# One layer on one core: experts' matmuls half a slot behind the turns, outputs copied by VectorE, and one bank moved from scores to side work

### Which function is being tuned?

```python
h = W[ids]                                              # (4, 512, 256)
h = h + local_attention(layernorm(h)) @ Wo + bo         # windows of 128, each sees itself and the one before
z = layernorm(h)
q, k, v = split(z @ W_qkv + b_qkv)                      # 16 heads of 16
attn_out = softmax(q @ k.T / sqrt(16)) @ v              # full, no mask
gate = softmax(z @ W_gate + b_gate)                     # 8 experts
combine = gate where it is among the token's top 2, else 0
expert_out = z @ W_experts[e] + b_experts[e]            # for each expert e
h = h + attn_out + sum_e combine[e] * expert_out[e]
```

### What was edited?

The jobs "ex" of a pair move from two to three half slots after its "xs", so that the two kinds alternate between the halves of a slot. The copies of the experts' outputs from PSUM (`keep_outputs`) move from ScalarE to VectorE, in the half slot after the matmuls; their ring grows from two to four buffers, and they are stored two half slots later. Experts begin four half slots earlier in stages 5 and 6, and the combines two to three half slots earlier. In stages 5 and 6 the third bank of scores serves side jobs: scores use two banks there, side jobs three, and each user waits for the last user of the bank that it is given. From stage 6 on, VectorE normalises a turned output in the same half slot where few jobs stand ahead of it, rather than in the next.

```diff
+SWING, SWING_STAGES = 2, (5, 6)
@@
-    5: (("full", 2, -26), ("route", 0, -16), ("full", 3, -5), ("route", 1, 17), ("experts", 0, 22)),
-    6: (("route", 1, -15), ("experts", 0, -10), ("experts", 1, 14), ("combine", 0, 18), ("combine", 1, 26)),
-    7: (("experts", 1, -18), ("combine", 0, -14), ("combine", 1, -6), ("combine", 2, 10), ("combine", 3, 18)),
+    5: (("full", 2, -26), ("route", 0, -16), ("full", 3, -5), ("route", 1, 17), ("experts", 0, 18)),
+    6: (("route", 1, -15), ("experts", 0, -14), ("experts", 1, 10), ("combine", 0, 16), ("combine", 1, 24)),
+    7: (("experts", 1, -22), ("combine", 0, -16), ("combine", 1, -8), ("combine", 2, 7), ("combine", 3, 15)),
@@
-W_RING, X_RING, Y_RING = 6, 3, 2
-LOAD_STEP, W_STEP, KEEP_STEP, STORE_STEP, ADD_STEP = -5, -2, 3, 4, 6
+W_RING, X_RING, Y_RING = 6, 3, 4
+LOAD_STEP, W_STEP, EX_STEP, STORE_STEP, ADD_STEP = -5, -2, 3, 6, 8
@@
+OWN_STAGE = 6
+def turned_sooner(s, t):
+    jobs = half_slot_jobs(s, t) if s >= OWN_STAGE else []
+    names = [name for name, _, _ in jobs]
+    if "o" not in names:
+        return None
+    before = names[:names.index("o")]
+    return jobs[names.index("o")][1] if len(before) < 2 and not {"q", "v", "wo", "ex", "dx"} & set(before) else None
@@ def prep_jobs
-        jobs += [(name, b, i) for name, first in (("xs", 0), ("ex", 2)) for i in range(TILE_JOBS)
+        jobs += [(name, b, i) for name, first in (("xs", 0), ("ex", EX_STEP)) for i in range(TILE_JOBS)
@@
+def early_units(s, u):
+    return STAGES[s][0] == FULL and len(units_times_v(s, u)) == 2
+def bank_users():
+    for t in range(START_SLOTS):
+        for _ in half_slot_jobs(START, t):
+            yield "job", False
+    for s in range(len(STAGES)):
+        side, per = s in SWING_STAGES, BANKS[STAGES[s][0]] // 2
+        for u in range(UNITS):
+            sooner = early_units(s, u) and not side
+            for _ in range(per + sooner):
+                yield "score", side
+            for _ in half_slot_jobs(s, 2 * u):
+                yield "job", side
+            for _ in range(per - sooner):
+                yield "score", side
+            for _ in half_slot_jobs(s, 2 * u + 1):
+                yield "job", side
+    yield "job", False
+def assigned_banks():
+    used, tables = [(-1, None)] * 5, {"score": [], "job": []}
+    for k, (what, side) in enumerate(bank_users()):
+        allowed = {("score", False): (0, 1, SWING), ("score", True): (0, 1), ("job", False): (3, 4),
+                   ("job", True): (3, 4, SWING)}[what, side]
+        bank = min(allowed, key=lambda i: used[i][0])
+        tables[what].append((bank, used[bank][1]))
+        used[bank] = (k, (what, len(tables[what]) - 1))
+    return tables["score"], tables["job"]
+SCORE_BANKS, JOB_BANKS = assigned_banks()
@@ bank_of
-            return R[JOB[job] % 2]
+            return (ST + R)[JOB_BANKS[JOB[job]][0]]
@@ ScalarE: keep_outputs and its call go
-                        if step == KEEP_STEP + 2 * i:
-                            keep_outputs(b, i)
@@ ScalarE: exps
-                src = ST[n % 3]
+                src = (ST + R)[SCORE_BANKS[n][0]]
@@ VectorE: keep_outputs as it was on ScalarE, with
+                dve.tensor_copy(ys[n % Y_RING][:, :, :],
+                         bank_of(("ex", r, i))[:, :].rearrange("p (j d) -> p j d", j=2)).then_inc(s_ys, 1)
@@ VectorE: half_slot
-                    if name == "o":
+                    if name == "o" and turned_sooner(s, t - 1) is None:
                         normalise(of)
...
+                    if name == "ex":
+                        keep_outputs(of, i)
                     if name == "route":
                         expert_blocks(of)
+                if turned_sooner(s, t) is not None:
+                    normalise(turned_sooner(s, t))
                 for step in rows:
                     maxima(*step)
@@ TensorE: claim
-                n = JOB[job]
-                if n >= 2:
-                    name, of, i = JOBS[n - 2]
+                bank_free(JOB_BANKS[JOB[job]][1])
+                return bank_of(job)
+            def bank_free(user):
+                if user is not None and user[0] == "score":
+                    pe.wait_ge(s_prob, user[1] + 1)
+                if user is not None and user[0] == "job":
+                    name, of, i = JOBS[user[1]]
@@ TensorE: scores
-                if n >= 3:
-                    pe.wait_ge(s_prob, n - 2)
+                bank_free(SCORE_BANKS[n][1])
@@ TensorE: slot
-                early = kind == FULL and len(units) == 2
+                early = early_units(s, u)
+                sooner = early and s not in SWING_STAGES
+                if sooner:
+                    scores(s, u, per)
                 if early:
-                    scores(s, u, per)
                     for step in units:
                         times_v(*step)
                 half_slot(s, 2 * u, quarters[1])
-                for e in range(per + early, 2 * per):
+                for e in range(per + sooner, 2 * per):
```

More of the change, by code:

```diff
@@ L899, in copy_sorted @@
                 act.copy(xsT[n % 2][:, :], bank_of(("xs", r, i))[:, :]).then_inc(s_xsT, 1)
[L901 to L909, removed]
             def copy_shift(group):
@@ L1217, in add_biases, with keep_outputs @@
                                   ALU.add).then_inc(s_yb, 1)
+            def keep_outputs(r, i):
+                n = at(r, TILE_JOBS, i)
+                dve.wait_ge(s_ex_ps, n + 1)
+                if n == 0:
+                    dve.wait_ge(s_filled, 16 * EXPERT_TILES * PAIRS)
+                if n >= Y_RING:
+                    dve.wait_ge(s_stored[n % Y_RING], ring_count(n - Y_RING, Y_RING))
+                dve.tensor_copy(ys[n % Y_RING][:, :, :],
+                         bank_of(("ex", r, i))[:, :].rearrange("p (j d) -> p j d", j=2)).then_inc(s_ys, 1)
             def add_outputs(b, t):
@@ L1346, in claim @@
                         pe.wait_ge(s_ys, at(of, TILE_JOBS, i + 1))
-                return bank_of(job)
             def keep_warm(n):
@@ L1560, in scores @@
                     pe.wait_ge(s_shrow, 32 * (G * s + g + 1))
-                if n >= 3:
-                    pe.wait_ge(s_prob, n - 2)
-                keys, bank, Q, K = slice(kt * P, (kt + 1) * P), ST[n % 3], QS[s % 2], KS[s % 2]
+                bank_free(SCORE_BANKS[n][1])
+                keys, bank, Q, K = slice(kt * P, (kt + 1) * P), (ST + R)[SCORE_BANKS[n][0]], QS[s % 2], KS[s % 2]
                 if kind == FULL:
```

### Where does the old version spend its time?

How to read it: one execution, slowest core, us unless ns; L and a number is a source line. 1 busy time by engine, 2 the same in 40 slices (tenths; PEclk the granted TensorE clock), 3 DMA queues, 4 the chain that set the end, 5 groups by cost and what they waited for, 6 DMA issues and landing times.

```text
span 591.7 us, 9676 instructions
## 1 busy us (share of the span) xinstructions
PE 512.4 (87%) x3110; PEld 264.7 (45%) x3110; DVE 383.3 (65%) x844; ACT 322.7 (55%) x658; POOL 196.8 (33%) x270
## 2 busy tenths in 40 slices
PE   3968998989798879779998799989998887999975
PEld 2434655755564556333542243225554454455221
DVE  6737567564837854898759867985454544467772
ACT  1414654466556455546766567655465554465664
POOL 6432658233514320520104641222320022330551
PEclk9978999899999899999999999989999999899999
DMA  6364534132544742650122612459558596774331
GB/s 158 112 202 144 156 109 150 56 91 79 155 125 135 223 120 70 188 162 22 52 63 68 202 63 59 139 157 298 166 199 254 167 300 187 250 217 160 116 107 46
DMA packets 57413, 84.72 MB, mean 143 GB/s; under 512 B 10970, under 2 KB 44947, under 8 KB 54675
## 3 DMA queue, kind: packets, MB, share of 16 engines
q1 hardware_dynamic: 53314, 73.22, 41.2%
q0 software_dynamic: 3840, 10.49, 5.8%
q10 hardware_dynamic: 208, 0.40, 0.2%
HBM read 52.33 MB, written 31.46 MB: 142 GB/s over the span
## 4 chain that ended last, share of the span: by engine, by line
PE 56%; DVE 19%; DMA 8%; issue 5%; ACT 5%; POOL 4%; SPq 3%; ACTq 0%; DVEq 0%; POOLq 0%
PE OB L1592 11%; PE R L1370 9%; DVE neg_max L1077 7%; PE SC L1542 6%; PE R L1472 6%; PE ST L1565 5%; PE R L1385 4%; PE SC L1547 3%; DMA QS<-shiftT 2%; PE R L1430 2%; PE ST L1571 2%; DMA w_o<-in_L_ffn_W_experts 2%; PE R L1486 2%; PE SC L1552 2%; DVE neg_max L1085 2%
## 5 line engine op out<-in xcount | busy, mean ns | idle before, releaser
L1077 DVE TENSOR_REDUCE neg_max<-SC 128x1 f32<-128x512 f32 x256 | 169.7, 687 | 98.6 <-PE SC L1542 97.7
L936 ACT ACTIVATE prob<-ST 128x512 f32<-128x512 f32 x256 | 137.7, 599 | 84.9 <-PE ST L1565 73.1
L1542 PE MATMUL SC<-KS,QS 96*128 96x512 bf16 x256 | 98.7, 389 | 17.3 <-DVE neg_max L1077 14.4
L1592 PE MATMUL OB<-prob,VS 128*32 128x512 f32 (+2 forms) x1024 | 101.8, 495 | 2.4 <-POOL prob L736 2.3
L939 ACT ACTIVATE prob<-ST 128x512 f32<-128x512 f32 (+1 forms) x128 | 67.6, 543 | 36.5 <-PE ST L1571 35.7
L1565 PE MATMUL ST<-QS,KS 98*128 98x512 bf16 x256 | 80.1, 387 | 4.2 <-ACT prob L936 2.5
L736 POOL TENSOR_SCALAR_AFFINE_SELECT prob<-prob 128x512 f32<-128x512 f32 x64 | 40.5, 634 | 123.4 <-ACT prob L939 123.4
L1082 DVE TENSOR_REDUCE neg_max<-SC 128x1 f32<-128x128 f32 (+1 forms) x128 | 39.5, 349 | 35.3 <-PE SC L1552 35.0
L1085 DVE TENSOR_REDUCE neg_max<-SC 128x2 f32<-128x512 f32 x64 | 44.1, 689 | 27.4 <-PE SC L1552 26.4
L1542 PEld LDWEIGHTS SC<-KS,QS 96*128 96x128 bf16 x256 | 24.9, 97 | 79.3 <-DVE neg_max L1077 59.1
L1547 PE MATMUL SC<-KS,QS 96*128 96x256 bf16 (+1 forms) x256 | 48.4, 272 | 10.0 <-DVE neg_max L1085 4.8
(11 more groups left out here) (149 smaller groups left out, 724.0 us busy)
## 6 DMA issues: line engine op xcount, KB each, us to landing
scratch<-parts SPq DMA_DIRECT2D x96, 128.0 KB
QS<-scratch SPq DMA_DIRECT2D x42, 256.0 KB, 3.2
KS<-scratch SPq DMA_DIRECT2D x42, 256.0 KB, 3.7
x_sorted<-ys SPq DMA_DIRECT2D x48, 128.0 KB, 3.1
xs<-x_sorted SPq DMA_DIRECT2D x24, 256.0 KB, 4.9
y_sorted<-ys SPq DMA_DIRECT2D x24, 256.0 KB, 4.3
w_exp<-in_L_ffn_W_experts SPq DMA_DIRECT2D x16, 256.0 KB, 4.2
w_q<-in_L_ffn_W_experts SPq DMA_DIRECT2D x8, 256.0 KB, 3.9
```

Source lines behind the costliest of these rows:

```text
L936: act.activation(prob[:, u % 2, e, :], src[:, :], ACT.Exp, scale=SCALE).then_inc(s_prob, 1)
L1077: dve.tensor_reduce(own_max[:, i, head:head + 1], bank[:, :], AX.X, ALU.max, negate=True).then_inc(s_max, 1)
L1542: pe.matmul(bank[:, :], Q[0:SHIFT_ROW, head, i * P:(i + 1) * P], K[0:SHIFT_ROW, head, :], start=True, stop=True).then_inc(s_sc_ps, 1)
L1592: mm = pe.matmul(OB[VW * i:VW * (i + 1), columns], VS[s % 3][:, kt, v:v + VW], p_of, start=(kt == 0), stop=(kt == NT - 1), skip_group_chec ...
```

### What were the times without the change?

| what | before |
|---|---|
| time, median of 3 (lowest to highest) | 593.4 us (590.16 to 593.49) |
| the profiled execution: its own time / span of its profile | 593.39 us / 591.7 us |
| TensorE matmuls busy | 512.4 us (87%) |
| VectorE busy | 383.3 us (65%) |
| ScalarE busy | 322.7 us (55%) |
| GpSimd busy | 196.8 us (33%) |
| maxima of full row scores on VectorE (L1077), 128x512 | 256 of 687 ns |
| exponentials of full scores on ScalarE (L936), 128x512 | 256 of 599 ns |
| mean granted clock of TensorE | 0.97 |

### What was predicted before the run?

TensorE was taken to bound the kernel, with short holes: 9 to 10 us from closing them, perhaps 2 us of clock, less 2 to 3 us, about 9.5 us gained, 593.4 to 584 us; 8 in 10 between 575 and 592.

### What happened to the run time?

Run time went down by 3.4%.

The changed kernel takes 571.59 us (median of 4, 570.52 to 572.36) against 591.99 us for the kernel before on the same chip (median of 4, the three earlier ones and one more, 590.16 to 593.49): ratio 0.9655, 95% interval 0.9615 to 0.9696, 20.4 us less. Medians are of all executions; ratios leave out executions more than 1.5% above the fastest of the same kernel. The forecast was 584 us, with a range of 575 to 592: the direction held, the range did not. The profiled execution took 570.52 us, with a span of 568.8 us, against 593.39 and 591.7 us before.

The account below looks back on a forecast made before the run.

Parts of the forecast that it names:

- three waits: Ahead of the experts' matmuls: 6.6 us on VectorE's normalisation, 3.2 us on ScalarE's output copy, 2.1 us on one weight buffer.
- waits for the normalisation: Ahead of the experts' matmuls: a third side bank and earlier normalisation should remove about 5 of 6.6 us.
- waits for the outputs' copies: Ahead of the experts' matmuls: four output buffers and a VectorE copy should remove about 3 of 3.2 us.
- waits for expert weights: On one weight buffer: matmuls half a slot (about 3 us) later than placed should remove most of 2.1 us.
- waits for VectorE's maxima in stages 5 and 6: No gain was counted here; VectorE's 24 added copies, 16.5 us, should not hold the maxima much.
- half clock: A last stretch of 28 us at clock 0.88 loses about 3.4 us; perhaps 2 us return if holes close.
- given back to contention: Denser matmuls ask for weights sooner from queues already 0.72 to 0.76 busy; 2 to 3 us off the gain.
- the clock's term: In the last stretch, clock 0.88 over 28 us: perhaps 2 of about 3.4 us return if preceding holes close.
- the deduction: On weight loads: 2 to 3 us taken off the gain for denser matmuls asking sooner from busy queues.
- Closing holes: Ahead of the experts' matmuls: removing normalisation, copy and weight waits should gain 9 to 10 us.
- The way to slower: VectorE's copies and normalisations hold row scores' banks, scores wait for ScalarE: 12 us less half the gain, 600 us; slower 0.10.
- the earlier start moves work between stages and removes none: Experts started four half slots sooner only move TensorE work between stages; no gain was counted.

### Why the prediction's direction was right and its size was half

The main cause: two parts of the change, the experts' matmuls half a slot later and the third bank for side jobs, closed every hole of TensorE ahead of the experts' matmuls in stages 5 and 6. With these two parts alone the kernel took 574.50 us against 592.44 (ratio 0.9663), and the full change has 0.9655; TensorE's idle time in stage 6 is 11.9 us before, 0.0 with the two parts and 0.1 with the full change.

The prediction said that TensorE bounds the stretch, that its holes are the price, and that three waits stand ahead of the experts' matmuls. That was right. It summed 9.5 us; 20.4 us were measured. Term by term, for stages 5 to 7:

| term | predicted us | in the two profiles, us |
|---|---|---|
| waits for the normalisation | 5 of 6.6 | 6.6, none left |
| waits for the outputs' copies | 3 of 3.2 | 3.2, none left |
| waits for expert weights | most of 2.1 | 3.5, none left |
| waits for VectorE's maxima in stages 5 and 6 | none | 2.4 (3.3 to 0.9) |
| half clock | 2 of 3.4 | 5.9 (busy TensorE 220.0 to 214.1) |
| given back to contention | 2 to 3 lost | none seen |

- **The step that failed is the sum: the holes were undersized, the clock's term was small, and the deduction had no ground.** Closing holes was put at 9 to 10 us; TensorE's idle time in stages 5 to 7 fell by 16.4 us. The normalisation's waits went whole, and the waits for maxima, put at nothing, lost 2.4 us.
- **The clock's term.** The prediction looked at one stretch at 0.88 and gave back 2 us. Two stretches of 6.83 us ran at half clock (1.2 instead of 2.4 GHz) before, at 395 and at 501 us, each costing up to 3.4 us. After the change no such stretch falls in stages 5 and 6; one of 3.4 us falls in stage 7. Not all of the 5.9 us is the change's: the two profiled executions lie 22.9 us apart and the medians 20.4. An estimate over more executions takes the span times what the mean granted clock lacks of 1, as if TensorE were always busy. It gives 15.7 us lost with the change (four executions, mean clock 0.9725, span 569.8 us), and 18.3 and 21.9 us in two sets of eight and seven executions of the kernel before (0.969 of 589.4 us, 0.963 of 591.1 us), so 3 to 6 us returned.
- **The deduction had no ground.** The prediction took 2 to 3 us off because denser matmuls ask for weights from busy queues. The queues did become busier (share of the DMA engines in stage 6 from 0.73 to 0.86), and a load of `w_exp`, one of the weight buffers, took 4.8 us to land instead of 4.2 (medians). But the matmuls had moved half a slot away from their loads, and TensorE waited for no weight in stages 5 and 6.
- **The weights were undersized.** Only the buffer with the longest waits was counted (2.1 us); all of them have 3.5 us. More than that, they would have grown. With the third bank alone (583.70 us, ratio 0.9892) the normalisation's and the copies' waits were gone, and the weights' waits were 6.1 us. With the half slot added to the bank it took 574.50 us (ratio 0.9663), and these waits were gone. With the full change but the half slot undone, the kernel took 582.60 us (ratio 0.9841) and waited for weights again. By the ratios of these two pairs, as each time is set beside the kernel before on its own chip, the half slot is worth about 14 and 11 us of the 20, with wide intervals, as it acts on the wait that comes last once the others are gone.
- **The bank is worth about half of that, and beside the other parts it acts in stage 5.** The prediction credited it, together with the earlier normalisation, with 5 us of the five waits of 1.3 us for VectorE's normalisation. Alone it gained about 6 us (ratio 0.9892). Without the bank the changed kernel took 576.59 us (ratio 0.9754); stage 6 had no idle time all the same, and the loss lay in stage 5, whose idle time was 7.4 us instead of 1.9. There the change does not do the normalisation sooner. What the earlier normalisation is worth by itself was not run.
- **The copies by VectorE and the four buffers were credited with 3 us and earned nothing that shows.** With ScalarE's copies the changed kernel took 573.92 us, ratio 0.9709 (0.9666 to 0.9752), its stages 5 and 6 as long as the change's within 0.3 us. With two buffers and ScalarE, but the third bank and the half slot, TensorE had no wait for a copy of outputs left in stages 5 to 7 either. With VectorE's copies and four buffers, but without the third bank, one wait of 0.9 us for such a copy is left. The waits for copies were waits for a bank.
- **The way to slower did not happen.** VectorE's 24 copies (680 ns each, 16.3 us) and normalisations were to hold the maxima back, and scores on two banks were to wait for ScalarE. VectorE is busy 58.5 of the 85.2 us of stage 6, and TensorE waits for maxima less than before. From 345 to 506 us the weight loads of scores waited for ScalarE's exponentials 25 times, 9.7 us in all, and no matmul did. VectorE's busy time in the four stretches before sums to 57.4 us, not 57.5, which changes nothing.
- **That the earlier start moves work between stages and removes none stays about right.** With the experts of the changed kernel begun as late as before, it took 573.76 us, ratio 0.9687 (0.9613 to 0.9762). Maxima's waits of 2.9 us came back in stage 5, against 0.9, but stages 5 to 7 were as long (227.0 and 227.2 us), with 1.1 us more idle time and 1.3 us less busy time.

The Trainium skill (Perfetto Trace Analysis, Matmuls) says that independent matmul groups should rotate through different PSUM banks, so that one's evacuation overlaps the next one's matmuls. The trace agrees: with the third bank alone, 9.5 of 9.8 us of waits for readers of a bank ahead of the experts' matmuls went. All eight banks (two SC, three ST, two R and OB) were in use before too; what changed is which work had them.

What stays open: the half slot without any other part was not run, so the share of the two parts is known only from taking each out and from the bank alone. That the holes bring the half clock is not shown. No profile without holes at the experts' matmuls has a half-clock stretch in stage 6; but in stage 5, the same two waits for maxima stood ahead of such a stretch in the kernel before and had none behind them in the changed kernel with the later start, nor in the kernel with the half slot and the bank alone.

### What carries over to other kernels?

Where a full engine waits a little at several places in a row, sum all waits of the stretch, not the longest rows, and ask which one comes last once the others are gone: taking one away let the next grow from 3.5 to 6.1 us, and the part that put the matmuls further behind their loads was worth the most. A wait for a copy out of PSUM can be a wait for the bank; here another bank removed it, with the copying engine and its two buffers as before. If holes go, look at the granted clock behind them: half-clock stretches may go too, but count them as a chance and not as a sure part of the price, and compare several executions.

### What did the runs show of the hardware?

A copy of 128x512 f32 from PSUM to SBUF took 680 ns on VectorE and 586 ns on ScalarE. The Trainium skill (VectorE: DVE Perf Modes, The TRN2 errata) has cycle counts for such copies from which 658 and 570 ns come out as estimates; the traces lie 3% above both.

What TensorE did before the granted clock fell to half in stages 5 and 6: in the kernel before, it waited 0.97 and 1.17 us with 2.2 us between, and 1.88 and 1.39 us with 1.4 us between; with the bank alone 0.83 and 1.17 us, and 0.37 and 1.89 us; without the bank once 2.05 us. The five single waits of 1.31 us, 24 to 29 us apart from 413 to 515 us, had no fall within 10 us behind them. The first pair did not always bring a fall either: with the later start, and with the half slot and the bank alone, TensorE waited 0.82 and 1.17 us with 2.2 us between, in the same place, and the clock stayed full. The 6.8 us behind this pair, in the kernel before and then with the half slot and the bank alone (length, busy time and number of instructions on PE, PEld, DVE, ACT and POOL, granted clock, share of the DMA engines, GB/s):

```profile
395.40:402.20 6.80, 6.80 (x24) 2.00 (x23) 3.58 (x7) 2.60 (x5) 1.70 (x2) 0.50 0.88 249
```

```profile
396.50:403.30 6.80, 6.78 (x40) 2.82 (x41) 6.26 (x10) 4.37 (x9) 3.63 (x4) 1.00 0.79 234
```

At half clock TensorE did 24 matmuls in that time, at full clock 40, not all of the same kinds. So the waits alone do not tell whether the clock falls. In the change's stage 6, without holes, it stayed full for 85 us.
